# A macaron layer on one core: each group of 19 expert tiles of 256 slots as 3 tiles of 128 slots and 16 of 256

## The edit

Each group keeps 19 tiles, but the first 3 hold 128 slots and the other 16 hold 256. An expert's count is rounded up to 128; its pairs of 128 go to the large tiles and an odd half to a small one. The tables for any counts are computed by more VectorE operations (if the 16 large tiles do not take all pairs, one pair is split over two small tiles), as are the output rows. The loads, products, ReLU parts, variances and stores of a small tile have half the rows. The schedule of everything else by step number is as before.

```diff
     S2 = 2 * P
     NJ = GT + E - 1
     NP = 2 * NJ
+    PAIRS = GT
+    SINGLES = NJ - PAIRS
...
     slots_in = [nc.dram_tensor(f"slots_in{b}", (E * REG, 2 * D), F16).ap() for b in range(2)]
     w2_kept = nc.dram_tensor("w2_kept", (P, 2 * HC * E * D), F16).ap()
-    slots_out = [nc.dram_tensor(f"slots_out{b}", (NJ * S2, D), F32).ap() for b in range(2)]
+    slots_out = [nc.dram_tensor(f"slots_out{b}", ((PAIRS * S2 + SINGLES * P), D), F32).ap() for b in range(2)]
...
             return p // NJ, p % NJ
+
+
+        def halves(p):
+            return 1 if p % NJ < SINGLES else 2
+
+
+        def hidden(k):
+            return bank[k][:, :].rearrange("p (m t) -> p m t", m=2)
+
+
+        def part_of(p, v):
+            return v.rearrange("p m t -> p (m t)") if halves(p) == 2 else v[:, :, 0:P]
+
+
+        def turned_loads(p):
+            return 16 * sum(halves(q) for q in range(p % R_HT, p + 1, R_HT))
+
+
+        def stores(n, r):
+            return 16 * sum(S % 2 < halves(S // 2) for S in range(r, n, R_Y))
 
 
...
@@ -471,24 +509,26 @@
                         sp.wait_ge(sc_h[o], 32 * TO * (G + 1))
                     sp.wait_ge(sc_p[G % 2], 16 * E * (G // 2 + 1))
                     sp.wait_ge(r_tab, G + 1)
-                row = sp.value_load(rtab[0:1, G % 2, J:J + 1], min_val=0, max_val=(E - 1) * REG + GT * P - S2)
+                row = slot_row(p)
                 wait(sp, b_A, 2 * (p - R_HT + 1))
-                for k in range(2):
+                for k in range(halves(p)):
                     sp.dma_start_transpose(hT[:, p % R_HT, :, k * P:(k + 1) * P],
                                            slots_in[G % 2][bass.ds(row + k * P, P), :]).then_inc(l_hT[p % R_HT], 16)
                 wait(sp, b_h2, p - R_HS + 1)
-                sp.dma_start(hs[:, p % R_HS].rearrange("p s c d -> p s (c d)"),
-                             slots_in[G % 2][bass.ds(row, S2), :].rearrange("(s p) d -> p s d", p=P)
+                sp.dma_start(hs[:, p % R_HS, 0:halves(p)].rearrange("p s c d -> p s (c d)"),
+                             slots_in[G % 2][bass.ds(row, halves(p) * P), :].rearrange("(s p) d -> p s d", p=P)
                              ).then_inc(l_hs[p % R_HS], 16)
 
-            def store_slots(p, k):
+            def store_slots(p):
                 G, J = group(p)
-                S = 2 * p + k
-                sp.wait_ge(b_Y, S + 1)
-                if J == 0 and k == 0 and G >= 2:
-                    sp.wait_ge(c_acc, GT * (G - 1))
-                row = J * S2 + k * P
-                sp.dma_start(slots_out[G % 2][row:row + P, :], ysb[:, S % R_Y]).then_inc(st_y[S % R_Y], 16)
+                for k in range(halves(p)):
+                    S = 2 * p + k
+                    row = (J - SINGLES) * S2 + k * P if J >= SINGLES else PAIRS * S2 + J * P
+                    sp.wait_ge(b_Y, S + 1)
+                    if J == 0 and k == 0 and G >= 2:
+                        sp.wait_ge(c_acc, GT * (G - 1))
+                    sp.dma_start(slots_out[G % 2][row:row + P, :], ysb[:, S % R_Y]
+                                 ).then_inc(st_y[S % R_Y], 16)
 
             w2flat = w2all[:, :, :, :, :].rearrange("p a k e d -> p (a k e d)")
 
...
                     for r in range(R_Y):
-                        pool.wait_ge(st_y[r], 16 * uses(2 * NJ * (G + 1), r, R_Y))
+                        pool.wait_ge(st_y[r], stores(2 * NJ * (G + 1), r))
                     pool.wait_ge(r_pos, G + 1)
...
                 dve.tensor_copy(padp[:, b], padf[:, :]).then_inc(r_pad, 1)
-                dve.memset(first[:, 0:1], 0.0)
-                step(dve.tensor_scalar(ntl[:, :], carry[:, :], 1.0 / S2, (S2 - 1) / 2 / S2, ALU.mult, ALU.add))
-                step(dve.tensor_scalar(ntl[:, :], ntl[:, :], ROUND, None, ALU.add))
-                step(dve.tensor_scalar(ntl[:, :], ntl[:, :], ROUND, None, ALU.subtract))
-                for e in range(1, E + 1):
-                    step(dve.tensor_tensor(first[:, e:e + 1], first[:, e - 1:e], ntl[:, e - 1:e], ALU.add))
-                step(dve.tensor_tensor(ecmp, jrow[:, :].unsqueeze(2).to_broadcast([P, NJ, E - 1]),
-                                       first[:, 1:E].unsqueeze(1).to_broadcast([P, NJ, E - 1]), ALU.is_ge))
-                dve.tensor_tensor(eprod, ecmp, ntl[:, 0:E - 1].unsqueeze(1).to_broadcast([P, NJ, E - 1]), ALU.mult)
-                dve.tensor_scalar(valid, jrow[:, :], first[:, E:E + 1], None, ALU.is_lt)
-                step(dve.tensor_reduce(esum, ecmp, AX.X, ALU.add))
+                pairs, odd = kinds[:, 0], kinds[:, 1]
+
+                def rounded(x):
+                    step(dve.tensor_scalar(x, x, ROUND, None, ALU.add))
+                    step(dve.tensor_scalar(x, x, ROUND, None, ALU.subtract))
+
+                step(dve.tensor_scalar(nhalves, carry[:, :], 1.0 / P, (P - 1) / 2 / P, ALU.mult, ALU.add))
+                rounded(nhalves)
+                step(dve.tensor_scalar(pairs, nhalves, 0.5, -0.25, ALU.mult, ALU.add))
+                rounded(pairs)
+                dve.tensor_copy(values_of[:, 0], jrow[:, 0:E])
+                dve.scalar_tensor_tensor(out=values_of[:, 1], in0=pairs, scalar=float(S2), in1=regbase[:, :],
+                                         op0=ALU.mult, op1=ALU.add)
+                step(dve.scalar_tensor_tensor(out=odd, in0=pairs, scalar=-2.0, in1=nhalves, op0=ALU.mult, op1=ALU.add))
+                step(dve.tensor_tensor(kinds_prod, kinds.unsqueeze(2).to_broadcast([P, 2, E, E]),
+                                       before[:, :, :].unsqueeze(1).to_broadcast([P, 2, E, E]), ALU.mult))
+                dve.tensor_scalar(most, pairs[:, E - 1:E], odd[:, E - 1:E], -1.0, ALU.add, ALU.add)
+                step(dve.tensor_reduce(kinds_before, kinds_prod, AX.X, ALU.add))
+                dve.tensor_scalar(split, kinds_before[:, 0, E - 1:E], pairs[:, E - 1:E], PAIRS + 0.5, ALU.add, ALU.is_ge)
+                js = jrow[:, 0:PAIRS + 1]
+                step(dve.tensor_tensor(ecmp, js.unsqueeze(2).to_broadcast([P, PAIRS + 1, E - 1]),
+                                       kinds_before[:, 0, 1:E].unsqueeze(1).to_broadcast([P, PAIRS + 1, E - 1]), ALU.is_ge))
+                dve.scalar_tensor_tensor(out=wanted, in0=split.to_broadcast([P, SINGLES]), scalar=-2.0,
+                                         in1=jrow[:, 0:SINGLES], op0=ALU.mult, op1=ALU.add)
+                step(dve.tensor_tensor(eprod, ecmp, pairs[:, 0:E - 1].unsqueeze(1).to_broadcast([P, PAIRS + 1, E - 1]),
+                                       ALU.mult))
+                dve.tensor_reduce(esum, ecmp, AX.X, ALU.add)
+                dve.tensor_tensor(match, wanted.unsqueeze(2).to_broadcast([P, SINGLES, E]),
+                                  kinds_before[:, 1].unsqueeze(1).to_broadcast([P, SINGLES, E]), ALU.is_equal)
                 step(dve.tensor_reduce(isum, eprod, AX.X, ALU.add))
-                step(dve.tensor_tensor(isum, jrow[:, :], isum, ALU.subtract))
-                step(dve.scalar_tensor_tensor(out=isum, in0=isum, scalar=float(S2), in1=valid, op0=ALU.mult,
-                                              op1=ALU.mult))
-                dve.tensor_copy(etab[:, b, :], esum)
-                step(dve.scalar_tensor_tensor(out=valid, in0=esum, scalar=float(REG), in1=isum, op0=ALU.mult, op1=ALU.add))
-                dve.tensor_copy(rtab[:, b, :], valid).then_inc(r_tab, 1)
+                dve.tensor_scalar(lim, esum, E - 1.5, 64.0, ALU.is_lt, ALU.mult)
+                dve.tensor_tensor(match, match, odd.unsqueeze(1).to_broadcast([P, SINGLES, E]), ALU.mult)
+                step(dve.tensor_tensor(isum, js, isum, ALU.subtract))
+                step(dve.scalar_tensor_tensor(out=isum, in0=lim, scalar=most, in1=isum, op0=ALU.add, op1=ALU.min))
+                dve.tensor_tensor(match_prod, match.unsqueeze(1).to_broadcast([P, 2, SINGLES, E]),
+                                  values_of.unsqueeze(2).to_broadcast([P, 2, SINGLES, E]), ALU.mult)
+                step(dve.tensor_scalar(isum, isum, 0.0, float(S2), ALU.max, ALU.mult))
+                step(dve.scalar_tensor_tensor(out=isum, in0=esum, scalar=float(REG), in1=isum, op0=ALU.mult, op1=ALU.add))
+                step(dve.tensor_reduce(single, match_prod, AX.X, ALU.add))
+                step(dve.tensor_scalar(split_rows, jrow[:, 0:2], float(P), isum[:, PAIRS:PAIRS + 1], ALU.mult, ALU.add))
+                for k, own in enumerate((esum[:, PAIRS:PAIRS + 1].to_broadcast([P, 2]), split_rows)):
+                    last = dve.scalar_tensor_tensor(out=single[:, k, 0:2], in0=own, scalar=split, in1=single[:, k, 0:2],
+                                                    op0=ALU.mult, op1=ALU.add)
+                step(last)
+                dve.tensor_copy(etab[:, b, SINGLES:NJ], esum[:, 0:PAIRS])
+                dve.tensor_copy(etab[:, b, 0:SINGLES], single[:, 0])
+                dve.tensor_copy(rtab[:, b, SINGLES:NJ], isum[:, 0:PAIRS])
+                dve.tensor_copy(rtab[:, b, 0:SINGLES], single[:, 1]).then_inc(r_tab, 1)
 
 
```

(94 more changed lines are left out.)

## The computation

```python
def ffn(h):                                   # called on layer_norm(x)
    g = softmax(layer_norm(h, rn_g, rn_b) @ router_w.T)
    top2_w, top2_idx = top_k(g, 2); top2_w = top2_w / (sum(top2_w) + 1e-8)
    hid = relu(layer_norm(einsum('bsd,edh->bseh', h, w1), ln_g, ln_b))
    expert_out = einsum('bseh,ehd->bsed', hid, w2)
    return layer_norm(sum(top2_w * take(expert_out, top2_idx)), on_g, on_b)

def attn(x):                                  # linear causal attention, 16 heads of 16
    Q, K, V = heads(x @ Wq.T + bq), heads(x @ Wk.T + bk), heads(x @ Wv.T + bv)
    Z = cumsum(V outer K, over the sequence)
    return (Q . Z) @ Wo.T + bo

x = x + 0.5 * ffn(layer_norm(x))
x = x + attn(layer_norm(x))
x = x + 0.5 * ffn(layer_norm(x))
```

## Baseline

| What | Before |
|---|---|
| time, median of three | 1032.31 us |
| profiled execution: time, span | 1031.2 us, 1029.4 us |
| TensorE busy | 837.8 us (81%) |
| VectorE busy | 728.3 us (71%) |
| ScalarE busy | 501.2 us (49%) |
| GpSimd busy | 563.3 us (55%) |
| chain that ended last | TensorE 47%, VectorE 18%, issue 11%, GpSimd 8%, ScalarE 6%, DMA 5%, SyncE 5% |
| granted TensorE clock, mean | 0.94 |

### Its profile

How to read it: one execution, slowest core, us unless ns; L and a number is a source line. 1 busy time by engine, 2 the same in 40 slices (tenths; PEclk the granted TensorE clock), 3 DMA queues, 4 the chain that set the end, 5 groups by cost and what they waited for, 6 DMA issues and landing times.

```text
span 1029.4 us, 26790 instructions
## 1 busy us (share of the span) xinstructions
PE 837.8 (81%) x8660; PEld 652.0 (63%) x8660; DVE 728.3 (71%) x2097; ACT 501.2 (49%) x950; POOL 563.3 (55%) x632
## 2 busy tenths in 40 slices
PE   2471799999998997888888888888999999999600
PEld 1461587888887784555556555556878888888500
DVE  5578857778777764589789867756667676878355
ACT  3734366433444363657677664543664433444211
POOL 4473324572456462687787467772245714555374
PEclk9995799999999898999999999998999999999855
DMA  9064644576576411111213122436446856665343
GB/s 327 37 213 124 190 111 132 163 204 143 145 160 160 123 53 40 44 33 48 62 44 63 35 56 69 138 87 146 103 115 180 215 124 164 162 165 140 123 143 112
DMA packets 191290, 126.06 MB, mean 122 GB/s; under 512 B 126389, under 2 KB 180921, under 8 KB 190649
## 3 DMA queue, kind: packets, MB, share of 16 engines
q1 hardware_dynamic: 177890, 89.72, 33.6%
q0 software_dynamic: 12288, 33.57, 10.8%
q10 hardware_dynamic: 984, 1.07, 0.3%
HBM read 50.89 MB, written 47.19 MB: 95 GB/s over the span
## 4 chain that ended last, share of the span: by engine, by line
PE 47%; DVE 18%; issue 11%; POOL 8%; ACT 6%; DMA 5%; SPq 5%; ACTq 0%; DVEq 0%; POOLq 0%
PE banks L1982 4%; PE banks L1967 4%; PE banks L1968 4%; PE banks L1969 4%; PE banks L1984 4%; PE banks L1983 4%; PE banks L2074 3%; POOL area L720 3%; PE banks L1943 2%; PE banks L2076 2%; PE banks L2075 2%; PE banks L1944 2%; PE banks L2189 2%; SPq L541 2%; DMA area<-slots_out,pos 2%
## 5 line engine op out<-in xcount | busy, mean ns | idle before, releaser
L640 POOL TENSOR_TENSOR stds<-vare,expo 128x4 f32<-128x4 f32 x76 | 81.0, 1066 | 216.0 <-DVE vare L955 215.3
L1982 PE MATMUL banks<-w2all,area 128*128 x608 | 166.1, 273 | 4.0 <-DVE area L969 4.0
L1967 PE MATMUL banks<-area,w1h 128*128 128x256 f16 x608 | 168.0, 276 | 0.0
L1968 PE MATMUL banks<-area,w1h 128*128 128x256 f16 x608 | 167.8, 276 | 0.0
L1969 PE MATMUL banks<-area,w1l 128*128 128x256 f16 x608 | 167.6, 276 | 0.0
L1983 PE MATMUL banks<-w2all,area 128*128 x608 | 165.7, 273 | 0.0
L1984 PE MATMUL banks<-w2all,area 128*128 x608 | 165.7, 273 | 0.0
L969 DVE SCALAR_TENSOR_TENSOR area<-banks,area 128x512 f16<-128x512 f32 x152 | 104.4, 687 | 69.8 <-ACT area L1510 69.4
L1510 ACT ACTIVATE area<-banks 128x512 f16<-128x512 f32 x152 | 89.8, 591 | 119.7 <-PE banks L1969 118.0
L632 POOL DMA_INDIRECT slots_in<-area,spos x96 | 102.7, 1070 | 39.8 <-issue 26.2
L767 POOL TENSOR_TENSOR area<-area 128x512 f16<-128x512 f32 x64 | 79.7, 1256 | 75.5 <-ACT area L1730 75.2
(11 more groups left out here) (278 smaller groups left out, 2195.3 us busy)
## 6 DMA issues: line engine op xcount, KB each, us to landing
area<-slots_in SPq DMA_DIRECT2D x76, 256.0 KB, 3.1
slots_out<-area SPq DMA_DIRECT2D x152, 128.0 KB, 2.4
X<-in_L_attn_x_dram SPq DMA_DIRECT2D x8, 512.0 KB, 8.3
slots_in<-zrow SPq DMA_DIRECT2D x16, 256.0 KB, 2.4
area<-area SPq DMA_DIRECT2D x256, 16.0 KB
out_dram<-X SPq DMA_DIRECT2D x32, 128.0 KB, 2.5
area<-slots_in SPq DMA_TRANSPOSE x152
area<-in_L_ffn_w_dram SPq DMA_DIRECT2D x4, 512.0 KB, 11.2
```

The source lines that it names most:

```text
L1967: pe.matmul(o, w1h[c][m][:, bass.ds(e, 1), :], a[:, c], start=(c == 0), stop=False)
L1968: pe.matmul(o, w1h[c][m][:, bass.ds(e, 1), :], a[:, KC + c], start=False, stop=False)
L1982: pe.matmul(o, Rh[:, p % 2, k, rows], w2h[k][:, bass.ds(e, 1), :], start=(k == 0), stop=False)
```

## A guess before measuring

TensorE was taken to bound the expert stage. From 1032.3 us, 26 us were taken off for the small tiles and 5 us added for VectorE's tables: about 1011 us, between 999 and 1025 us in 8 of 10 cases.

## Measured

Change in run time: -0.76%.

The changed kernel takes 1021.81 us (median of five runs, 1020.08 to 1023.72) against 1031.48 us for the kernel before in the same runs: ratio 0.9924, 95% interval 0.9901 to 0.9947. That is 9.7 us faster by the medians, where 21 us had been forecast.

The account below looks back on a forecast made before the run.

Parts of the forecast that it names:

- 26 us for the small tiles: Expert stage, TensorE: twelve tiles of 128 rows save 39 us at most, of which 26 us were counted on.
- 5 us for the tables: VectorE's longer tables and output positions: on the chain before the second groups, partly hidden elsewhere, 5 us in all.
- 3.4 us a group: VectorE: about 7 more operations in the table and 7 for the positions, together about 3.4 us per group.
- two thirds of the 39 us: Expert stage: of the 39 us TensorE saves at most on twelve small tiles, 26 us were expected to arrive.
- The round through the engines: Short expert steps: Gram, variance, power, transposed row, layer 1 and two ReLU parts would show in 3.3 us.
- the missing third: Part of the 39 us not expected to arrive, for the engine round and ScalarE's token rows in first groups.
- a step of 3.3 us: Small tile's TensorE time: 16 matmuls at 0.117 us and 24 at 0.058 us, 3.27 us, saving 3.27 us.
- a single pair of router matmuls: Router matmuls of 4 columns, same 128x128 load, follow after 0.02 us, so weight load does not bind short matmuls.
- The slower outcome named beforehand: Short steps stay near 6.5 us, leaving only longer tables, four times 3.4 us: 1046 us; chance of slower 0.08.

## Looking back

### Why the prediction was wrong

**The main cause.** The change gained only 9.7 us (1031.48 to 1021.81 us) because the longer VectorE chain for the tables and output rows costs 14 to 18 us, nearly all of it on the path. With the new tables and all tiles at 256 rows the kernel took 1047.7 us against 1029.9 before; with nothing but small VectorE operations added to the kernel before, as long in all as the new ones (17.6 us of VectorE), it took 1048.1 us against 1030.6; and with the small tiles but the old, shorter table (a kernel that leaves out the second half of three tiles of 256 rows in each group) it took 1006.6 us, 24.0 us faster than before. That is a price of 17.8, 17.5 and 24.0 - 9.7 = 14.3 us. The forecast was 26 us for the small tiles less 5 us for the tables. The direction was right and the size was not: the step that failed is the price of the tables, 5 us in the sum, which is 14 to 18 us in the runs.

**What was wrong in that term.** Three things, each read from the traces.

- Length. I counted 7 operations more in a table and 7 in the output rows, 3.4 us a group. That is about the number of those that wait for the operation before (6 and 8 by the code); the rest hold the engine too. In all it is 16 more in a table (20 to 36 in the trace, 3.83 to 6.2 us where nothing stands between them) and 11 more in the output rows (4 to 15, 1.08 to 3.1 us), 4.3 us a group.
- Number. The table is made 4 times, but the output rows 5 times: the third group's are computed in the attention and again in the first step of the second mixture. Together 4 x 2.3 + 5 x 2.0 = 19.2 us more of VectorE, where 4 x 3.4 = 13.6 had been counted.
- Hiding, the largest. The prediction let 8.6 of the 13.6 us hide. With the new tables on full tiles 16.4 us of the 19.2 came out at the last step, so about 2.8 us hid. In steps 11 and 12 of the third group VectorE was already busy for 11.95 of 13.49 us before the change. In the view of busy time by stretch of the kernel before the columns are PE, PEld, DVE, ACT, POOL, granted clock, DMA share, GB/s:

```profile
790.12:803.61 13.49, 13.25 (x123) 11.03 (x121) 11.95 (x54) 5.21 (x10) 7.91 (x8) 1.00 0.68 148
```

TensorE's 13.25 us draws the eye away from that. VectorE, at 89% over these two steps, has 1.5 us of room there, and the table and the output rows want 4.3. And they stand ahead of the variance of tile p+2 in VectorE's order, for which GpSimd's power, the standard deviation and then TensorE wait. The chain that ended last after the change, at step 12 of the third group:

```profile
791.38 0.15 DVE choice L988
791.56 0.17 DVE choice L989
...
793.92 0.30 DVE choice L1003
794.24 0.07 DVE pos L1004
...
794.83 0.34 DVE area L1032
795.21 0.24 DVE vare L1037
...
795.52 0.57 POOL stds L678
```

Fourteen small operations (L988 to L1003, eleven of them left out here) and a copy (L1004), then the variance (L1032, L1037), then the power (L678).

**Not the clock.** The mean granted clock fell from 0.94 to 0.926 with the change. Below is the first step of the first mixture, with the change and with small tiles and the old table (columns as above):

```profile
105.07:120.75 15.68, 6.07 (x44) 4.41 (x43) 13.78 (x52) 5.04 (x11) 4.08 (x4) 0.50 0.89 255
102.06:115.43 13.37, 6.08 (x44) 4.38 (x44) 12.06 (x41) 5.04 (x11) 4.08 (x4) 0.50 0.92 266
```

Both ran at the lower level of the clock (0.50, 1.2 GHz), and TensorE, ScalarE and GpSimd did the same work. VectorE has 11 operations and 1.7 us more, and the step is 2.3 us longer.

**That two thirds of the 39 us would arrive: the sum held, partly by luck.** The 39 us are what the matmul counts say the small tiles save at most, and 26 us of it were forecast. The kernel with small tiles and the old table is 24.0 us faster by its median, and in its trace (its fastest run) the last step starts 27.3 us earlier (933.3 against 960.6). But the parts are others: the first groups gave 6.0 and 7.0 us in their first four steps, the other steps of either mixture only 4.2 and 3.6 us, and 3.3 us at the start of the first step and 3.2 across the attention were in no term of mine. That the smaller loads of the first tiles bring these last two is argued from the places, and was not tried by itself.

**The round through the engines.** It was named as the reason for the missing third: the way from a tile's Gram product over variance, power and standard deviation to layer 1 would show in a step of 3.3 us. That step was itself misread, as the saving of a small tile does not fall into one step: its Gram product runs two steps earlier and its second layer one step later. With three small tiles in a row a step keeps at least 8 Gram and 12 second-layer matmuls, which with 24 short ones makes 3.7 us (an estimate: 0.117 us each from 6.54 us for the 56 matmuls of a full step, and half of it for the short ones). The shortest step after the change, the second of the fourth group, took 4.06 us, and TensorE was busy for 4.00 of it:

```profile
840.85:844.91 4.06, 4.00 (x48) 3.38 (x46) 2.16 (x10) 1.50 (x4) 1.01 (x1) 1.00 0.47 132
```

That short matmuls are really shorter, which the prediction had read from a single pair of router matmuls, held. The first and the twelfth layer-1 matmul of this step after, in TensorE's timeline:

```profile
840.85 0.22 PE L2052 MATMUL banks<-area,w1h 128*128 128x128 f16 x1
...
841.46 0.22 PE L2054 MATMUL banks<-area,w1l 128*128 128x128 f16 x1
```

That is one every 0.055 us; with 256 rows it is one every 0.109 us (850.90 to 852.10 us before). Elsewhere the second and third of three small tiles, also 3.7 us by that estimate, took 5.4 to 6.2 us (first and third group) and 5.8 us (places 9 and 10 of the fourth, when the small tiles stood at 8 to 10), so something else bounds those. In the second and fourth group the first weighting of a gathered output comes on top, which stands ahead of TensorE's needs in ScalarE's order: ScalarE waited 8.26 us for that gather in the fourth group, and TensorE 4.14 us behind it. Moving the small tiles away from there (places 8, 9 and 10) took 1020.9 us, no measurable change, and setting them apart (6, 10 and 14) 1019.1 us. What exactly bounds three short steps in a row away from the gather stays open, and so does how much is won by setting them apart.

**The strongest other side.** The slower outcome named beforehand, 1046 us with only the tables left, needed small tiles without any gain. The tables alone did take 1047.7 us, so 13.6 us unhidden was nearer to their price than the 5 in the sum; but the small tiles' gain stood against it.

### What to carry to other kernels

Before small operations are added to an engine that is not the bottleneck, look up its busy share in the very steps where they go, and what stands behind them in its order: at 89%, ahead of a value that the matmuls wait for, 4.3 us of bookkeeping made three steps 3.6 us longer. Count how often each is called, and every instruction of the diff. When work is moved from a busy engine into index arithmetic, price both, and time the arithmetic alone, by putting idle operations of the same total time into the old kernel.

### What the runs showed of the hardware

A VectorE operation on 64 elements per partition takes only 1.4 times as long as one on 1. From the groups of VectorE after, 781 to 795 us (busy us, mean ns of one, idle ahead):

```profile
L998 DVE TENSOR_TENSOR choice<-choice 128x1 f32<-128x1 f32 x1 | 0.2, 159 | 0.0
...
L999 DVE TENSOR_TENSOR choice<-choice 128x64 f32<-128x64 f32 x1 | 0.2, 226 | 0.0
...
L1002 DVE TENSOR_TENSOR choice<-choice 128x128 f32<-128x128 f32 x1 | 0.3, 291 | 0.0
```

159, 226 and 291 ns lie on a line of some 158 ns plus 1.04 ns per element (an estimate from these three), so the number of operations is most of the price of such a table, and its size little. The Trainium skill, VectorE: DVE Perf Modes, section on the TRN2 errata (operations with an SBUF source pay a fixed extra latency per instruction), says that the extra is a fixed cost of each instruction and weighs most on small operands; this trace agrees in that the fixed part outweighs the elements up to 128. How much of the 158 ns is that extra, no run here shows.
